# All loads on one queue in the order of need, with tile-contiguous tokens and a new instruction order

## The chip, the cores and the metric

The kernel runs on one Trainium2 chip, on 8 cores. Each core computes one sequence of the batch and no core waits for another. The metric is the device time of the slowest core, in microseconds (us).

## What is computed

Input x is (8, 512, 128); `L` is a layer norm over the last axis without scale.

```
x = x + attention(L(x))   # 16 heads of 8, rotary positions, causal window of 64 back, softmax
x = x + ffn(L(x))         # 8 experts of width 256, top 2: h = silu(x W1) * (x W2), y = h W3
x = x + scan(L(x))        # state space: delta = clip(softplus(..)), 16 states, linear recurrence
x = x + ffn(L(x))         # the same experts again
```

## The kernel before

A core holds its 512 tokens in the tile `X` as 4 tiles of 128 tokens by 128 channels (tile n is `X[:, n, :]`). All five engines run straight programs without loops. A table, `SCHEDULE`, lists some 316 steps such as `rope:0`. Each engine goes through this one list and does its own part of each step that it has a part in, so the table sets the order on every engine; semaphores hold a part until its inputs are there.

The steps of the attention, for tile n (DVE is VectorE, ACT ScalarE, POOL GpSimd, PE TensorE):

- The sums of tile 0 (L322 to L324) stand ahead of the table; `stat:0` makes those of tiles 1 to 3 on DVE (L330, L333) and their inverse roots on POOL (L573, L575). It waits for the transfer of X's tiles 1 to 3.
- `xn:n`: DVE centers and scales the tile (L341), PE transposes it with the identity (L787), ACT copies it (L636). There is one buffer for the centered tile.
- `qkv:n`: PE (L798 to L800) computes q, k and the values into one PSUM bank. `rope:n`: DVE multiplies by cosines and sines (L355 to L358). `va:n`: ACT copies the values (L640).
- `stack:n`: DVE adds and splits q (L362 to L366), POOL does so for k (L583, L586). `tr:n`: PE transposes both, ACT copies them (L645). `vz:0`: POOL clears the rest of the values' tile `a_v` (L616, L617).
- `m:k`, `red:k` (k is 2n or 2n+1, half the heads): PE makes scores, DVE takes their maxima (L380, two reductions a step). `neg:n` (L385), `q2:n` (L390), `p:k`, `e:k` (ACT, L654), `v:k`, `yc:n` (L396), `y:n`, `yt:n`, `out:n` go from there to the sum into X.

Beside it the expert weights are split in a high and a low f16 part. `wh:k` on ACT (L663) makes the high part of two experts' W1, W2 or W3. `wl:k` makes the low one: steps 0 to 2 on DVE (L421), 3 to 11 on POOL in two instructions, a scaling (L592, written as `w_w<-w_w`) and a difference (L594). `norm:k` is a layer norm in three links: sums on DVE (`norm:0`, L432), root on POOL (`norm:1`, L603 and L605), centering on DVE (`norm:2`, L438). `casts:0` on DVE makes constants of the scan (L371, L373). Then come `enter`, `route`, `gates`, and per expert `up`, `split` (POOL, L556) and `down`; the scan has `decay`, `drive`, `state`, `gather`.

Loads before: SyncE's queue (SP) issues X's tile 0, `ident`, X's tiles 1 to 3, `masks`, w1, w2, four tables of the scan and w3 (L1059 to L1064). ScalarE's queue issues `qkvT`, `small`, `idents` and `projT` (L627). x lies in DRAM as (512, 128), so each row of a transfer has 512 bytes. PE works on idle data 11 times (L765) before its first transpose and waits for `ident`.

Of the kernel before, what the change touches and what calls it, by code (L numbers as in the profile page):

```python
# [100 lines left out]
v:6 v:7 casts:0 wl:10 yt:2 up:1 y:3 wh:11 out:2 split:0 split:1 up:2 gates:0 yt:3 down:0 up:3 out:3 split:2 down:1
norm:3 norm:4 up:4 down:2 split:3 norm:5 up:5 down:3 split:4 split:5 up:6 down:4 enter:1 wl:11 up:7 down:5 split:6
split:7 up:8 route:1 up:9 down:6 split:8 gates:1 up:10 down:7 split:9 split:10 norm:6 norm:7 up:11 down:8 split:11
up:12 norm:8 down:9 up:13 split:12 scan_in:0 down:10 delta_1:0 down:11 delta_2:0 up:14 parts:0 down:12 split:13
inputs_B:0 up:15 decay:0 drive:0 drive:1 split:14 down:13 state:0 state:1 decay:1 inputs_C:0 decay:2 split:15 drive:2
down:14 drive:3 decay:3 gather:0 state:2 state:3 decay:4 down:15 norm:9 norm:10 drive:4 drive:5 norm:11 decay:5
decay:6 scan_in:1 state:4 state:5 delta_1:1 drive:6 decay:7 drive:7 delta_2:1 parts:1 state:6 state:7 decay:8
inputs_B:1 gather:1 gather:2 decay:9 drive:8 drive:9 state:8 state:9 decay:10 inputs_C:1 gather:3 scan_out:0
scan_sum:0 norm:12 decay:11 drive:10 drive:11 decay:12 decay:13 norm:13 norm:14 state:10 state:11 enter:2 gather:4
decay:14 drive:12 drive:13 route:2 decay:15 state:12 state:13 gather:5 up:16 drive:14 drive:15 gates:2 up:17 gather:6  # L110
# [10 lines left out]
LOW_ON_VECTOR = (0, 1, 2)  # L121


def layers(nc, sb, psum, sem, X, K, W, M, x_in, x_out, dram, groups, loaded):
# [181 lines left out]
    with nc.Block() as block:  # L306

        @block.vector
        def _(dve):
# [33 lines left out]
            def rope(n):  # L343
# [6 lines left out]
                if n == 0:  # L350
                    dve.wait_ge(*loaded["small"])
# [200 lines left out]
        def _(pool):  # L552
# [72 lines left out]
        def _(act):  # L625
            def load(name):
                act.dma_start((K[name] if name in K else W[name])[:], dram[name]).then_inc(loaded[name][0], 16)  # L627

            for name in ("qkvT", "small", "idents", "projT"):
                load(name)  # L630
# [130 lines left out]
        def _(pe):  # L761
# [46 lines left out]
            def turned_stacks(n):  # L808
# [387 lines left out]
```

## Time and profile before

| what | us |
|---|---|
| runs | 168.65, 177.99, 167.07 (median 168.65) |
| the profiled execution | 167.72 |
| span of its slowest core (core 2) | 165.3 |
| spans of its eight cores | 162.4 to 165.3 |
| busy PE, DVE, ACT, POOL on that core | 137.9, 124.8, 88.9, 97.0 |

The span runs from the first to the last instruction of a core; the execution's time has what lies around it as well. Times in rows count from the start of the core's span. A line number of the profile is that of the kernel before.

### The profile page before, as it was taken

To read this page: it belongs to the slowest core of one execution; us is meant where nothing else is said; L and a number is where in the kernel's file an instruction comes from. 1 tells how busy PE (TensorE), PEld (TensorE's weight loads), DVE (VectorE), ACT (ScalarE), POOL (GpSimd) and SP (SyncE) were. 2 spreads that over 40 slices of the span, in tenths; PEclk is the share of its full clock that TensorE was granted. 3 is DMA by queue.
4 is the path that set the end of the run, shared out by engine and by line. 5 is a ranking of instruction groups with operands and counts; after the bars stand their busy time and mean duration, and the time that the engine had idled before them with its cause. 6 is when DMAs were issued, how large, how long until landed. Compare 5 with 4: busy or idle time off the path is not lost.

```text
span 164.7 us, 4420 instructions; the slowest of 8 cores (162.4 to 165.3 us)
## 1 busy us (share of the span) xinstructions
PE 137.9 (84%) x1672; PEld 101.5 (62%) x1673; DVE 124.8 (76%) x340; ACT 88.9 (54%) x180; POOL 97.0 (59%) x100
## 2 busy tenths in 40 slices
PE   7838997988999699999976975397787999999962
PEld 2424663664568598889865653154354778988951
DVE  3288598977657588598688999959999968786651
ACT  3013159686388356654899546435563544655540
POOL 2277111499999868959213986065436958455580
PEclk9975599999999999999999999879999999999999
DMA  3899300000000000000000000000000000001001
GB/s 111 259 307 335 144 4 2 4 4 0 4 8 0 4 0 0 4 2 4 0 0 0 4 0 0 0 6 2 0 0 0 4 0 0 4 7 31 0 0 32
DMA packets 2916, 5.29 MB, mean 32 GB/s; under 512 B 400, under 2 KB 2384, under 8 KB 2512
## 3 DMA queue, kind: packets, MB, share of 16 engines
q1 hardware_dynamic: 2320, 4.65, 8.8%
q10 hardware_dynamic: 576, 0.37, 0.8%
q8 instruction: 13, 0.21, 0.6%
q14 instruction: 7, 0.06, 0.1%
HBM read 4.76 MB, written 0.26 MB: 31 GB/s over the span
## 4 chain that ended last, share of the span: by engine, by line
PE 38%; POOL 26%; DVE 16%; ACT 8%; issue 7%; DMA 4%; SPq 0%; DVEq 0%; POOLq 0%; ACTq 0%
POOL w_w L592 8%; PE bank L924 5%; PE bank L926 5%; PE bank L925 5%; POOL m_hl L556 5%; POOL s_hc L566 4%; DVE s_hst L527 4%; DMA X<-x_dram 4%; PE bank L964 3%; DVE a_mx L380 3%; PE bank L966 3%; PE bank L965 3%; PE bank L997 3%; PE bank L1030 2%; POOL w_w3l L594 2%
## 5 line engine op out<-in xcount | busy, mean ns | idle before, releaser
L556 POOL TENSOR_TENSOR m_hl<-m_hf,m_hh 128x512 f16<-128x512 f32 x32 | 36.8, 1161 | 25.5 <-ACT m_hh L696 25.2
L467 DVE TENSOR_TENSOR m_hf<-m_su,bank 128x512 f32<-128x512 f32 x32 | 21.8, 682 | 12.5 <-ACT m_su L689 4.9
L689 ACT ACTIVATE m_su<-bank 128x512 f32<-128x512 f32 x32 | 19.1, 596 | 20.5 <-PE bank L926 20.3
L566 POOL TENSOR_TENSOR s_hc<-s_hst,s_Crep 128x512 f32<-128x512 f32 x16 | 20.2, 1273 | 15.0 <-DVE s_hst L527 14.7
L964 PE MATMUL bank<-w_w3h,m_hh 128*128 128x128 f16 x128 | 23.1, 219 | 3.1 <-DVE X L477 1.6
L997 PE MATMUL bank<-s_parts,k_sel 128*128 128x256 f16 x128 | 17.5, 276 | 8.4 <-DVE s_parts L508 3.5
L966 PE MATMUL bank<-w_w3h,m_hl 128*128 128x128 f16 x128 | 23.1, 219 | 0.0
L965 PE MATMUL bank<-w_w3l,m_hh 128*128 128x128 f16 x128 | 23.1, 219 | 0.0
L696 ACT CAST m_hh<-m_hf 128x512 f16<-128x512 f32 x32 | 19.5, 614 | 6.1 <-DVE m_hf L467 6.1
L477 DVE SCALAR_TENSOR_TENSOR X<-bank,m_gate,X 128x128 f32<-128x128 f32 x64 | 19.4, 344 | 3.3 <-PE bank L966 3.0
L745 ACT ACTIVATE s_abar<-bank,k_small 128x256 f32<-128x256 f32 x32 | 13.4, 471 | 13.1 <-PE bank L997 13.0
L997 PEld LDWEIGHTS bank<-s_parts,k_sel 128*128 128x128 f16 x128 | 11.4, 99 | 14.2 <-issue 5.3
L924 PE MATMUL bank<-m_xh,w_w1h 128*128 128x256 f16 x64 | 17.4, 273 | 1.4 <-ACT m_su L689 1.3
L924 PE MATMUL bank<-m_xh,w_w2h 128*128 128x256 f16 x64 | 17.5, 273 | 0.4 <-DVE m_hf L467 0.4
L926 PE MATMUL bank<-m_xh,w_w2l 128*128 128x256 f16 x64 | 17.4, 273 | 0.0
L925 PE MATMUL bank<-m_xl,w_w2h 128*128 128x256 f16 x64 | 17.4, 273 | 0.0
L926 PE MATMUL bank<-m_xh,w_w1l 128*128 128x256 f16 x64 | 17.4, 272 | 0.0
L925 PE MATMUL bank<-m_xl,w_w1h 128*128 128x256 f16 x64 | 17.4, 272 | 0.0
L964 PEld LDWEIGHTS bank<-w_w3h,m_hh 128*128 128x128 f16 x128 | 12.5, 98 | 5.5 <-POOL m_hl L556 3.7
L592 POOL TENSOR_SCALAR w_w<-w_w 128x512 f32<-128x512 f32 x9 | 13.5, 1495 | 0.8
L965 PEld LDWEIGHTS bank<-w_w3l,m_hh 128*128 128x128 f16 x128 | 12.5, 98 | 0.2
L966 PEld LDWEIGHTS bank<-w_w3h,m_hl 128*128 128x128 f16 x128 | 12.5, 98 | 0.0
(155 smaller groups left out, 306.1 us busy)
## 6 DMA issues: line engine op xcount, KB each, us to landing
w_w<-w_dram SPq DMA_DIRECT2D x3, 1024.0 KB, 11.5
k_sel<-sel_dram SPq DMA_DIRECT2D x1, 512.0 KB, 10.3
out_dram<-X SPq DMA_DIRECT2D x2, 128.0 KB, 1.9
w_qkvT<-qkvT_dram ACTq DMA_DIRECT2D x1, 192.0 KB, 3.1
X<-x_dram SPq DMA_DIRECT2D x1, 192.0 KB, 5.8
k_masks<-masks_dram SPq DMA_DIRECT2D x1, 128.0 KB, 5.7
w_BC<-BC_dram SPq DMA_DIRECT2D x1, 128.0 KB, 10.7
X<-x_dram SPq DMA_DIRECT2D x1, 64.0 KB, 2.9
```

The costliest lines, as they stand in the source:

```text
L467: dve.tensor_tensor(hf[:, n % 2, :], su[:, n % 2, :], v, ALU.mult).then_inc(h_ready, 1)
L556: pool.tensor_tensor(hl[:, n % 4].rearrange("p c t -> p (c t)"), hf[:, n % 2, :], hh[:, n % 4].rearrange("p c t -> p (c t)"), ALU.subtract ...
L566: pool.tensor_tensor(hc[:, k % 4], hst[:, p], Crep[:, s, :].unsqueeze(1).broadcast_to([P, 2, HT]), ALU.mult).then_inc(hc_ready, 1)
L592: pool.tensor_scalar(w, w, W_UP[n], None, ALU.mult).then_inc(w_scaled, 1)
L696: act.copy(hh[:, n % 4].rearrange("p c t -> p (c t)"), hf[:, n % 2, :]).then_inc(hh_ready, 1)
L924: pe.matmul(out, wh, xh[:, b, :], start=True, stop=False)
L925: pe.matmul(out, wh, xl[:, b, :], start=False, stop=False)
L926: return pe.matmul(out, wl, xh[:, b, :], start=False, stop=True)
L964: pe.matmul(out, hh[:, slot, c, tok], W["w3h"][:, e, c, :], start=(c == 0), stop=False)
L965: pe.matmul(out, hh[:, slot, c, tok], W["w3l"][:, e, c, :], start=False, stop=False)
L966: ins = pe.matmul(out, hl[:, slot, c, tok], W["w3h"][:, e, c, :], start=False, stop=(c == HC - 1))
L997: ins = pe.matmul(bank[:, j, :], K["sel"][:, g * P:(g + 1) * P], parts[:, s, part, low, :], start=(low == 0), stop=(low == 1))
```

## The change

1. Loads: ScalarE issues none. SP issues X's tile 0, `first`, X's tile 1, X's tiles 2 and 3, `second`, then w1, w2, the scan's tables and w3 as before. `first` is one tile of 594 floats a partition with `qkvT`, `ident` and the parts of `small`; `second` has 512 floats with `mask_q`, `mask_k`, the two short identities and `projT`. PE waits for `first` before its first transpose and for `second` at `tr:0`.
2. x and the output lie in DRAM as (128, 4, 128), so a partition's tiles are contiguous: rows of 512 bytes for one tile, 1024 for two. The host brings them into and out of that form.
3. `stat:1` makes the sums of tile 1, `stat:2` those of tiles 2 and 3, each with its own transfer and its own root on POOL. Both stand ahead of `xn:1`.
4. The table is new in nearly all rows; the work in it is the same.

```diff
 SCHEDULE = """
-xn:0 qkv:0 va:0 stat:0 rope:0 xn:1 qkv:1 stack:0 tr:0 xn:2 rope:1 m:0 va:1 va:2 qkv:2 vz:0 xn:3 m:1 stack:1 tr:1 red:0
+xn:0 qkv:0 stat:1 stat:2 xn:1 qkv:1 rope:0 stack:0 va:0 vz:0 tr:0 xn:2 rope:1 va:1 m:0 xn:3 va:2 stack:1 wh:0 red:0
...
+STATS = ((0,), (1,), (2, 3))
...
             def stat(k):
 
-                dve.wait_ge(x_rest, 16)
-                for t in range(1, NT):
+                dve.wait_ge((x_second, x_rest)[k - 1], 16)
+                for t in STATS[k]:
                     dve.bn_stats(ast[:, t, :], X[:, t, :]).then_inc(stats_ready, 1)
...
             def center(n):
 
-                dve.wait_ge(arstd_ready, min(n, 1) + 1)
+                dve.wait_ge(arstd_ready, min(n, 2) + 1)
...
             def root_of(k):
 
-                those = slice(0, 1) if k == 0 else slice(1, NT)
+                those = slice(STATS[k][0], STATS[k][-1] + 1)
...
         @block.scalar
         def _(act):
-            def load(name):
-                act.dma_start((K[name] if name in K else W[name])[:], dram[name]).then_inc(loaded[name][0], 16)
-
-            for name in ("qkvT", "small", "idents", "projT"):
-                load(name)
...
             keep_busy(bank[0][:], 11)
-            pe.wait_ge(*loaded["ident"])
+            pe.wait_ge(*loaded["first"])
...
-            sp.dma_start(X[:, 0:1, :], xin[:, 0:1, :]).then_inc(x_first, 16)
-            load("ident")
-            sp.dma_start(X[:, 1:NT, :], xin[:, 1:NT, :]).then_inc(x_rest, 16)
-            for group in ("masks", "w1", "w2", "s", "w3"):
+            sp.dma_start(X[:, 0:1, :], x_in[:, 0:1, :]).then_inc(x_first, 16)
+            load("first")
+            sp.dma_start(X[:, 1:2, :], x_in[:, 1:2, :]).then_inc(x_second, 16)
+            sp.dma_start(X[:, 2:NT, :], x_in[:, 2:NT, :]).then_inc(x_rest, 16)
+            for group in ("second", "w1", "w2", "s", "w3"):
                 load(group)
...
-    maps = [{"x_dram": np.ascontiguousarray(a["L0_attn_a_x"][c]), **shared} for c in range(CORES)]
+    maps = [{"x_dram": np.ascontiguousarray(a["L0_attn_a_x"][c].reshape(NT, P, C).transpose(1, 0, 2)), **shared}
+            for c in range(CORES)]
```

DVE before, from the centering of tile 0 (`a_xn`) to that of tile 2. `a_st` and `a_mv` are the sums, `a_rot_cos` and `a_rot_sin` are `rope:0`, `a_rot` and `a_qs` `stack:0`:

```order
L341 TENSOR_SCALAR a_xn<-X,a_mv,a_rstd 128x128
L330 BN_STATS a_st<-X 128x6 x3
L333 BN_AGGR a_mv<-a_st 128x2 x3
L355 TENSOR_TENSOR a_rot_cos<-bank,k_small 128x256
L357 TENSOR_TENSOR a_rot_sin<-bank,k_small 128x32x4
L358 TENSOR_TENSOR a_rot_sin<-bank,k_small 128x32x4
L341 TENSOR_SCALAR a_xn<-X,a_mv,a_rstd 128x128
L362 TENSOR_TENSOR a_rot<-a_rot_cos,a_rot_sin 128x256
L363 TENSOR_TENSOR a_qs<-a_rot_cos,a_rot_sin 128x32x8
L366 TENSOR_TENSOR a_qs<-a_rot,a_qs 128x16x8
L341 TENSOR_SCALAR a_xn<-X,a_mv,a_rstd 128x128
```

The same stretch of DVE after:

```order
L345 TENSOR_SCALAR a_xn<-X,a_mv,a_rstd 128x128
L334 BN_STATS a_st<-X 128x6
L337 BN_AGGR a_mv<-a_st 128x2
L334 BN_STATS a_st<-X 128x6 x2
L337 BN_AGGR a_mv<-a_st 128x2 x2
L345 TENSOR_SCALAR a_xn<-X,a_mv,a_rstd 128x128
L359 TENSOR_TENSOR a_rot_cos<-bank,k_first 128x256
L361 TENSOR_TENSOR a_rot_sin<-bank,k_first 128x32x4
L362 TENSOR_TENSOR a_rot_sin<-bank,k_first 128x32x4
L366 TENSOR_TENSOR a_rot<-a_rot_cos,a_rot_sin 128x256
L367 TENSOR_TENSOR a_qs<-a_rot_cos,a_rot_sin 128x32x8
L370 TENSOR_TENSOR a_qs<-a_rot,a_qs 128x16x8
```

The sums of tile 1 have become a pair of their own, and the centering of tile 1 moved from behind `rope:0` to ahead of it; `xn:2` follows as before.

DVE before, from `red:3` to `stack:3` (`a_mx` is a step of maxima, `a_qs<-a_mx` `neg:1`, L421 the `wl` steps, `a_q2T` `q2:1`):

```order
L380 TENSOR_REDUCE a_mx<-bank 128x4 x2
L385 TENSOR_SCALAR a_qs<-a_mx 128x16
L421 SCALAR_TENSOR_TENSOR w_w1l<-w_w,w_w1h 128x512
L421 SCALAR_TENSOR_TENSOR w_w2l<-w_w,w_w2h 128x512
L390 COPY a_q2T<-psT 128x512
L380 TENSOR_REDUCE a_mx<-bank 128x4 x2
L362 TENSOR_TENSOR a_rot<-a_rot_cos,a_rot_sin 128x256
L363 TENSOR_TENSOR a_qs<-a_rot_cos,a_rot_sin 128x32x8
L366 TENSOR_TENSOR a_qs<-a_rot,a_qs 128x16x8
```

DVE after, from `red:3` to `wl:1`:

```order
L383 TENSOR_REDUCE a_mx<-bank 128x4 x2
L388 TENSOR_SCALAR a_qs<-a_mx 128x16
L366 TENSOR_TENSOR a_rot<-a_rot_cos,a_rot_sin 128x256
L367 TENSOR_TENSOR a_qs<-a_rot_cos,a_rot_sin 128x32x8
L370 TENSOR_TENSOR a_qs<-a_rot,a_qs 128x16x8
L393 COPY a_q2T<-psT 128x512
L383 TENSOR_REDUCE a_mx<-bank 128x4 x2
L424 SCALAR_TENSOR_TENSOR w_w2l<-w_w,w_w2h 128x512
```

`stack:3` moved up behind `neg:1`; `wl:0` moved out of the piece, to ahead of `rope:3`.

DVE after, from `yc:1` to `norm:0` (L435); L374 and L376 are `casts:0`, the last L383 is `red:7`, `X<-X,psT` are `out:0` and `out:1`:

```order
L399 COPY a_yc<-bank 128x512
L393 COPY a_q2T<-psT 128x512
L383 TENSOR_REDUCE a_mx<-bank 128x4 x2
L374 TENSOR_SCALAR w_D_diag<-k_first 128x128
L376 MEMSET w_shift 128x1 x2
L416 TENSOR_TENSOR X<-X,psT 128x128
L418 BN_STATS m_st<-X 128x6
L405 RECIPROCAL a_rden<-bank 128x16
L409 TENSOR_TENSOR a_yn<-bank,a_rden 128x128
L383 TENSOR_REDUCE a_mx<-bank 128x4 x2
L416 TENSOR_TENSOR X<-X,psT 128x128
L418 BN_STATS m_st<-X 128x6
L435 BN_AGGR m_mv<-m_st 128x2 x2
```

Before, `red:7` stood directly behind `norm:0`, and `casts:0` much later, in the first experts' steps. On POOL the order around it is the same: `stack:3`, `wl:3` to `wl:6`, `norm:1`, `wl:7` to `wl:10`.

## Rows read from the trace of the kernel before

**Rows 1.** Cores: span of a core and its mean granted TensorE clock

```profile
core 2: 165.3 us, clock 0.953
...
core 5: 162.4 us, clock 0.963
...
core 7: 163.2 us, clock 0.969
```

**Rows 2.** The page, part 4: shares of the chain that ended last

```profile
PE 38%; POOL 26%; DVE 16%; ACT 8%; issue 7%; DMA 4%; SPq 0%; DVEq 0%; POOLq 0%; ACTq 0%
POOL w_w L592 8%; PE bank L924 5%; PE bank L926 5%; PE bank L925 5%; POOL m_hl L556 5%; POOL s_hc L566 4%; DVE s_hst L527 4%; DMA X<-x_dram 4%; PE bank L964 3%; DVE a_mx L380 3%; PE bank L966 3%; PE bank L965 3%; PE bank L997 3%; PE bank L1030 2%; POOL w_w3l L594 2%
```

**Rows 3.** Timeline of POOL, core 2: start, duration, engine, line, operation [idle before <-releaser]

```profile
12.35 2.60 POOL L617 MEMSET a_v<- 128x2944 f32 x1
...
31.51 1.51 POOL L592 TENSOR_SCALAR w_w<-w_w 128x512 f32<-128x512 f32 x1
...
42.66 0.22 POOL L603 TENSOR_SCALAR m_spread<-m_mv 128x2 f32<-128x2 f32 x1
```

**Rows 4.** Timeline of POOL, its first L592: core 5, then core 7

```profile
28.91 1.51 POOL L592 TENSOR_SCALAR w_w<-w_w 128x512 f32<-128x512 f32 x1
...
28.30 1.51 POOL L592 TENSOR_SCALAR w_w<-w_w 128x512 f32<-128x512 f32 x1
```

**Rows 5.** Timeline of SP, core 2: issues of loads

```profile
1.17 0.42 SPq L1059 DMA_DIRECT2D k_ident<-ident_dram  x1
1.64 0.43 SPq L1063 DMA_DIRECT2D X<-x_dram  x1
```

**Rows 6.** DMA issues, core 2: queue, count, KB each, us from issue to landing

```profile
w_qkvT<-qkvT_dram ACTq DMA_DIRECT2D x1, 192.0 KB, 3.4
X<-x_dram SPq DMA_DIRECT2D x1, 192.0 KB, 6.5
k_masks<-masks_dram SPq DMA_DIRECT2D x1, 128.0 KB, 7.1
...
X<-x_dram SPq DMA_DIRECT2D x1, 64.0 KB, 2.9
```

**Rows 7.** Timeline of DVE, core 2, 8 to 13 us

```profile
8.16 0.68 DVE L330 BATCH_NORM_STATS2 a_st<-X 128x6 f32<-128x128 f32 x3 [2.51 <-DMA X<-x_dram]
...
9.61 0.28 DVE L358 TENSOR_TENSOR a_rot_sin<-bank,k_small 128x128 f32<-128x128 f32 x1
...
12.30 2.72 DVE L341 TENSOR_SCALAR a_xn<-X,a_mv,a_rstd 128x128 f32<-128x128 f32 x1
```

**Rows 8.** Timeline of DVE, core 5, 5 to 9 us

```profile
5.98 0.68 DVE L330 BATCH_NORM_STATS2 a_st<-X 128x6 f32<-128x128 f32 x3
...
8.93 0.34 DVE L341 TENSOR_SCALAR a_xn<-X,a_mv,a_rstd 128x128 f32<-128x128 f32 x1
```

**Rows 9.** Timeline of TensorE's weight loads, core 2: the first transpose

```profile
5.76 0.18 PEld L787 LDWEIGHTS psT<-k_ident,a_xn 128*128 128x128 f32 x1 [0.59 <-issue]
```

**Rows 10.** Timeline of DVE, core 2, 27 to 31 us

```profile
27.66 0.69 DVE L421 SCALAR_TENSOR_TENSOR w_w1l<-w_w,w_w1h 128x512 f16<-128x512 f32 x1
...
29.20 1.28 DVE L380 TENSOR_REDUCE a_mx<-bank 128x4 f32<-128x512 f32 x2
...
30.39 0.41 DVE L362 TENSOR_TENSOR a_rot<-a_rot_cos,a_rot_sin 128x256 f32<-128x256 f32 x1
```

**Rows 11.** Timeline of ACT, core 2: `wh:3`

```profile
28.80 0.63 ACT L663 ACTIVATE w_w1h<-w_w 128x512 f16<-128x512 f32 x1
```

**Rows 12.** Timeline of DVE, core 2, 35 to 53 us

```profile
35.64 0.69 DVE L396 COPY a_yc<-bank 128x512 f32<-128x512 f32 x1 [0.94 <-PE bank L879]
...
41.31 0.25 DVE L432 BATCH_NORM_AGGREGATE m_mv<-m_st 128x2 f32<-128x6 f32 x2
...
52.25 0.67 DVE L371 TENSOR_SCALAR w_D_diag<-k_ident,k_small 128x128 f32<-128x128 f32 x1
```

**Rows 13.** Windows, 98 to 112 us, core 2, then 7 (PE, PEld, DVE, ACT, POOL busy; clock)

```profile
98.00:112.00 14.00, 9.17 (x67) 5.38 (x68) 11.95 (x25) 7.06 (x18) 5.71 (x5) 0.88 0.01 2
...
98.00:112.00 14.00, 9.77 (x67) 5.67 (x65) 10.79 (x21) 6.34 (x16) 5.37 (x5) 0.76 0.01 2
```

More of the change, by code:

```diff
@@ L101 @@
[L101 to L110, printed above, removed]
@@ new lines @@
+qkv:2 m:1 tr:1 qkv:3 rope:2 red:1 neg:0 stack:2 q2:0 m:2 red:2 tr:2 wl:0 p:0 m:3 e:0 wh:1 rope:3 red:3 neg:1 p:1 v:0
+stack:3 q2:1 m:4 va:3 red:4 v:1 wl:1 e:1 wh:2 wh:3 wh:4 e:2 tr:3 p:2 m:5 yc:0 red:5 neg:2 e:3 y:0 p:3 yt:0 wh:5 wh:6
+wh:7 wl:2 v:2 v:3 wh:8 yc:1 e:4 wl:3 q2:2 red:6 casts:0 m:6 out:0 wl:4 y:1 p:4 m:7 red:7 yt:1 wd:0 wl:5 out:1 norm:0
+neg:3 p:5 v:4 q2:3 wl:6 yc:2 fill:0 v:5 p:6 norm:1 wh:9 e:5 wh:10 e:6 norm:2 wh:11 fill:1 y:2 enter:0 e:7 wl:7 wl:8
+p:7 route:0 up:0 yt:2 yc:3 v:6 v:7 wl:9 wl:10 out:2 up:1 y:3 gates:0 split:0 up:2 split:1 yt:3 down:0 up:3 down:1
@@ new lines @@
+out:3 split:2 split:3 norm:3 up:4 down:2 norm:4 norm:5 up:5 down:3 split:4 split:5 up:6 wl:11 down:4 enter:1 up:7
+split:6 down:5 route:1 up:8 split:7 down:6 up:9 down:7 norm:6 split:8 split:9 up:10 gates:1 up:11 norm:7 split:10
+down:8 norm:8 up:12 split:11 down:9 split:12 scan_in:0 up:13 down:10 delta_1:0 down:11 delta_2:0 up:14 parts:0 down:12
+split:13 inputs_B:0 up:15 decay:0 drive:0 down:13 drive:1 split:14 decay:1 inputs_C:0 state:0 state:1 decay:2 drive:2
+down:14 drive:3 split:15 decay:3 state:2 state:3 gather:0 down:15 norm:9 drive:4 drive:5 norm:10 norm:11 decay:4
@@ L350, in rope @@
                 if n == 0:
-                    dve.wait_ge(*loaded["small"])
+                    dve.wait_ge(*loaded["first"])
                 dve.wait_ge(qkv_up, n + 1)
@@ L665, in scan_weights @@
             def scan_weights(k):
-                act.wait_ge(*loaded["small"])
+                act.wait_ge(*loaded["first"])
                 act.wait_ge(wd_up, 1)
@@ L812, in turned_stacks @@
                 if n == 0:
-                    pe.wait_ge(*loaded["idents"])
+                    pe.wait_ge(*loaded["second"])
                     pe.wait_ge(stacks_made, 3)
@@ L1095, in build @@
         K = {n: keep("k_" + n, list(s), dt) for n, s, dt in (
-            ("ident", (P, P), F32), ("idents", (P, 2, P), U16), ("masks", (P, 2, 2, P), U16), ("small", (P, SMALL), F32), ("sel", (P, G * P), F16), ("selT", (P, SUBS * QUARTER), F32),)}
+            ("first", (P, FIRST), F32), ("second", (P, SECOND), F32), ("sel", (P, G * P), F16),
+            ("selT", (P, SUBS * QUARTER), F32),)}
         W = {n: keep("w_" + n, list(s), F32) for n, s in (
-            ("qkvT", (P, 3 * C)), ("projT", (P, C)), ("w1", (P, E, HID)), ("w2", (P, E, HID)),
+            ("w1", (P, E, HID)), ("w2", (P, E, HID)),
             ("w3", (P, E, HC, C)), ("xd", (RANK, 2, P)), ("BC", (P, 2, P)))}
@@ L1107, in build @@
         groups = {
-            "ident": ("ident",), "qkvT": ("qkvT",), "small": ("small",), "idents": ("idents",), "masks": ("masks",),
-            "projT": ("projT",), "w1": ("w1",), "w2": ("w2",), "w3": ("w3",), "s": ("xd", "BC", "sel", "selT"),
+            "first": ("first",), "second": ("second",), "w1": ("w1",), "w2": ("w2",), "w3": ("w3",), "s": ("xd", "BC", "sel", "selT"),
         }
```

85 lines of the change are left out of this document (41 added, 44 removed).

## The prediction

> **What bounds the kernel now.** I read the cores first, then the shares of the chain that ended last, then what starts that chain, and then the front of two cores side by side. The reader is to see three things.
>
> First, the eight cores run the same program and differ by up to 2.9 us in span: core 2, the slowest, takes 165.3 us, core 5 takes 162.4 and core 7 takes 163.2 [rows 1]. The profiled execution took 167.72 us, so 2.4 us lie around the span of core 2. The other runs shown took 168.65 (their median), 167.07 and 177.99; I forecast against 167.72, which is 0.6% below that median.
>
> Second, the chain is 26% POOL and its largest single line is L592 [rows 2], the scaling that begins each `wl` step. On core 2 POOL starts its first one at 31.51, right behind its half of `stack:3`, and goes from one `wl` to the next until `norm:1` at 42.66 [rows 3]. From the first L592 on, the cores agree: core 2 needs 165.3 − 31.51 = 133.8 us to its end and core 5 162.4 − 28.91 = 133.5 [rows 1, 3, 4]. So what is gained before the first L592 is nearly all gained at the end.
>
> Third, where that front differs. X's tiles 1 to 3 come in one transfer of 192 KB. It is issued at 1.64 and takes 6.5 us on core 2 [rows 5, 6]; DVE sat idle 2.51 us and starts their sums at 8.16, on core 5 at 5.98 [rows 7, 8]. The difference of 2.18 us is 31.51 − 28.91 = 2.60 at the first L592 [rows 3, 4].
>
> **The change part by part.**
>
> *Transfers.* Before, X's rest stands third on SP's queue behind `ident`, with four transfers of ScalarE beside it (`qkvT`, `small`, `idents`, `projT`). Now the order is X tile 0 (64 KB), `first` (128 x 594 floats, 304 KB), tile 1 (64 KB), tiles 2 and 3 (128 KB), `second` (256 KB), then the weights as before. An issue takes SP 0.42 to 0.43 us and the next starts some 0.47 us later [rows 5], so tile 1 is issued at 1.64 and tiles 2 and 3 at 2.11. By the nearest rows, a transfer takes between 2.9 us (X tile 0) and 7.1 us (`masks`) from issue to landing [rows 6]: tiles 2 and 3 land between 5.0 and 9.2. What stands ahead of their end falls from X 256 KB, `ident` 64 and a share of 361 KB on the other queue to 560 KB in all, in rows of 512 to 2376 bytes; I take 6.0, what core 5 had.
>
> What that is worth: tile 1's sums no longer wait for tiles 2 and 3, and the centering `xn:1` is now ahead of `rope:0`. I take core 5's front for all cores: −2.6 us at the first L592 of core 2. If tiles 2 and 3 land at 8.1 as now, DVE does their sums (0.68 and 0.31 us), `xn:1`, whose root POOL has long made, and `rope:0`, some 0.7 us later than on core 5 (that is −1.9). At 9.2 it is −0.8. If the transfers cost nothing, DVE finds its `rope:0` bound by TensorE's QKV of tile 0, which began at the same time on both cores: −2.9.
>
> `first` replaces `ident` as what TensorE's first transpose waits for, and has the bytes of `ident`, `qkvT` and `small` together; `qkvT`, the largest of them, took 3.4 us [rows 6]. TensorE needs it at 5.76, where the transpose's weights are loaded (until then it waits for the centered tile) [rows 9], and `first`, issued at 1.17 [rows 5], has 4.6 us for it. I cost it at 0; the cover is those 4.6 us against 2.9 to 7.1, so at worst it is +2.5.
>
> The Trainium skill (DMA: Bandwidth & Descriptors, "Issuing engines are not separate DMA queues") says that transfers started by different engines run on the same 16 DMA engines and interleave, and that issuing from several saves only the sequencer's time. By it, leaving ScalarE's queue changes no rate and costs tiles 2 and 3 their later issue, 0.47 us, which the sum can do without, as the wait ends behind other work either way.
>
> ScalarE loses four issues, all ahead of a table load that nothing waits for: 0. Both stores go out in rows of 1024 bytes and not of 512. The last one ends the span, and its landing may shrink a little: I take −0.1 as an estimate, between 0 and the 0.3 by which loads of one size differ in landing.
>
> *`stack:3` ahead of `wl:1`, `q2:1` and `red:4`.* On DVE `wl:0`, `wl:1`, `q2:1` and `red:4` stand between `neg:1` and `stack:3`, from 27.66 to 30.39, 2.7 us [rows 10]. After, only `wl:0` is still done ahead of it (now before `rope:3`), some 0.6 us of its 0.69, as such steps overlap a little. So POOL's k half and the first L592 come up to 2.1 us earlier. It also needs `wh:3` of ScalarE, which ran at 28.80 and took 0.63 [rows 11], 2.1 us before L592, and which now follows `wh:1`, `e:1` and `wh:2`: that leaves about nothing to spare, so 2.1 is the most.
>
> *What this gain meets next.* Behind four `wl` steps stands `norm:1`, for which POOL waits on DVE's `norm:0`. POOL came to it at 42.66 and `norm:0` (two aggregates from 41.31, 0.25 us) was done at 41.56 [rows 3, 12]: 1.1 us to spare. POOL arrives 2.1 us earlier now, while on DVE `red:7` (the pair of reductions, 1.28 us) and `casts` (0.67) have moved ahead of `norm:0` and `wl:0` has moved out of the stretch: −0.6 + 1.2 + 0.6 = +1.2. If every idle gap in that stretch stays, `norm:0` is done at 42.8 on the old clock of core 2 and the whole 2.1 is gone: 0. If the longest of them, 0.94 before `yc:1` [rows 12], is filled by one of the steps that moved up, it is done at 41.9, and POOL starts `norm:1` 0.8 earlier than it did. If the new places cost DVE nothing at all, −2.1. I take −0.7, near the middle one, since TensorE hands out the inputs of these steps in nearly the old order.
>
> *The rest of the order.* After `norm:1` the rows are the same with neighbours exchanged (`down:7` ahead of `up:10`, `inputs_B:1` ahead of `parts:1`, `drive:14` behind `up:17`). I find no engine that gains or loses work: 0, between −1 and +1.
>
> *Eight cores.* If all have the front of core 5, the slowest is the one with the longest rest. Core 7 needs 163.2 − 28.30 = 134.9 us behind its first L592, core 2 133.8 [rows 1, 3, 4]. From that, +0.6, between 0 and +1.1.
>
> The sum against the profiled execution: 165.3 − 2.6 (front) − 0.7 (order, net) − 0.1 (stores) + 0.6 (slowest of eight) = 162.5, and 2.4 around it: **164.9 us**, 1.7% under 167.72.
>
> **The rivals.**
>
> *The order gives all of it.* Two things speak for it: DVE's idle gaps, and the race at `xn:2`. That centering took 2.72 us on core 2, where core 5's `xn:1` took 0.34 [rows 7, 8]; it started at 12.30 beside POOL's memset of `a_v`, which began at 12.35 and ran 2.60 [rows 3], and it ended with it. After, `xn:1` no longer stands between `rope:0` and `stack:0`, so DVE may reach `xn:2` first. Then it takes some 0.34 us, `rope:1` waits only for TensorE, and the k half of `stack:1` comes about 0.8 us earlier. The order that the rule below gives is this one. With it and the full 2.1: 165.3 − 2.6 − 2.1 − 0.8 − 0.1 + 0.6 + 2.4 = 162.7; with the 2.1 alone 163.5. Against it: POOL's steps between move up by as much, and the two starts are 0.05 us apart, so a tenth decides it.
>
> The Trainium skill (SBUF — State Buffer, "Who interferes with whom") says that VectorE in a two-port mode and GpSimd exclude each other for a whole instruction, and that whichever issues first blocks the other. By it the 2.7 us are a lost race, not a slow instruction. The trace agrees in that the centering ends with the memset.
>
> *The front's gain is paid back later.* Core 7 was 3.2 us ahead of core 2 at the first L592 and 2.1 at the end. Between 98 and 112 us its granted clock was 0.76, core 2's 0.88 [rows 13]: more of that stretch at the lower of the two levels, 1.2 and not 2.4 GHz, with TensorE busy 9.77 and 9.17 of 14 us. If all cores pay that (1.1 in place of the 0.6) and `norm:0` eats the order's gain, the time is 165.3 − 2.6 − 0.1 + 1.1 + 2.4 = 166.1, and with +0.4 from the reordered rest 166.5.
>
> *`first` is late, and the kernel is slower.* One transfer of 304 KB now holds the identity, and nothing on TensorE starts without it. If it takes the 7.1 us of `masks`, it lands at 8.3. The transpose of tile 0 starts 2.5 us later than at 5.76. On core 5 `rope:0` is over when `xn:1` starts at 8.93; it would end near 11.4, where core 2 had 9.9 [rows 7, 8], and TensorE stands idle as long as it did on core 2, so that the way from there to the first L592 is core 2's 21.6 us and not core 5's 20.0. The order's 0.7 remains: 165.3 + 1.5 − 0.7 − 0.1 + 0.6 + 2.4 = 169.0. It decides from a landing of about 7 us on; up to 5.8 it costs nothing. Against it: `qkvT`, with 192 of its 304 KB, took 3.4 us beside three others.
>
> *The loads do not land sooner.* Then the front is −1.9 and the time 165.6; this is an end of the forecast and no case of its own.
>
> **How the numbers follow.** The forecast, 164.9, has 0.45, with its own range 163.6 to 166.3. The whole gain of the order (162.7 to 163.5) has 0.30, the payback (166.1 to 166.5) 0.17, the late `first` (169.0) 0.08. A difference of 2% is about what a measurement of this kernel can tell from no change: that is below 164.4 and above 171.1. Faster by over 2%: nearly all of the second case, 0.27, and the lower part of the forecast, 0.08, so 0.35. Slower by over 2% needs the late `first` and a loss in the reordered rest as well: 0.04. Within 2%: 0.61. The range leaves out the fastest end of the second case and the slowest case: 162.3 to 167.9.
>
> **What would show it.** In the profile of the changed kernel: X's tiles 2 and 3 landing by 6.5 us on all cores, and cores that differ by less than 1.5 us at the first L592; that L592 between 26 and 28.5 us; TensorE's first transpose at 5.9 as before; an idle time of POOL before L603 (`norm:1`) of 0.5 to 2 us, put down to DVE's aggregate, which is the step that takes the order's gain; some 134 to 135 us from the first L592 to the end, plus that idle time. I would be wrong if the first transpose waits for `first`, if POOL does not wait at `norm:1`, or if the rest behind it changes by more than 1 us.

## The result and the profile after

The changed kernel takes 163.75 us (median of 4 runs, 161.71 to 164.54), the kernel before 168.32 in the same job (168.65 and 167.07 among them). The ratio is 0.973, 95% interval 0.967 to 0.979: 2.7% faster. Executions fall into a faster and a slower state (the 177.99 us of the kernel before is of the slower one), and every ratio here compares fast runs alone. The forecast was 164.9, which is 1.1 us too high; it gave "within 2%" a chance of 0.61, and what came, faster by over 2%, had 0.35.

The profiled execution took 163.97. Span and mean granted clock of each core (answers to [rows 1]):

```profile
core 0: 162.2 us, clock 0.968
core 1: 158.6 us, clock 1.000
core 2: 159.0 us, clock 0.989
core 3: 158.7 us, clock 0.998
core 4: 159.2 us, clock 0.989
core 5: 159.0 us, clock 0.999
core 6: 161.0 us, clock 0.979
core 7: 158.5 us, clock 1.000
```

Most cores gained 5 us and more: the median core went from 164.4 to 159.0. The slowest gained 3.2, from 165.3 to 162.2. Two questions follow: where do the 5 us come from, and what holds core 0? The page's shares of the chain that ended last (answers to [rows 2]) have changed hands:

```profile
PE 46%; DVE 27%; issue 9%; POOL 8%; ACT 7%; DVEq 0%; POOLq 0%; ACTq 0%
```

POOL had 26% and now has 8: of its L592, which stood on the chain nine times and took 8% of the span, one is left there (1.51 us at 63.21). The timeline of POOL on core 1 says why (answers to [rows 3]; L592 and L603 keep their numbers):

```profile
24.55 0.54 POOL L586 TENSOR_TENSOR a_ks<-a_rot,a_ks 128x128 f16<-128x128 f32 x1 [1.00 <-DVE a_rot L366]
25.96 1.53 POOL L592 TENSOR_SCALAR w_w<-w_w 128x512 f32<-128x512 f32 x1 [0.87 <-ACT w_w1h L658]
...
38.14 0.23 POOL L603 TENSOR_SCALAR m_spread<-m_mv 128x2 f32<-128x2 f32 x1 [0.68 <-DVE m_mv L435]
```

The first L592 starts at 25.96 and now waits 0.87 us for ScalarE's `wh:3`; at `norm:1` POOL waits 0.68 us for DVE. On all eight cores both waits are there, with the first L592 between 25.94 and 28.39.

The transfers (DMA issues: queue, count, KB, us from issue to landing; answers to [rows 6]; first core 0, then core 5, the slowest for each):

```profile
k_first<-first_dram SPq DMA_DIRECT2D x1, 297.0 KB, 4.4
X<-x_dram SPq DMA_DIRECT2D x2, 64.0 KB, 3.1
X<-x_dram SPq DMA_DIRECT2D x1, 128.0 KB, 4.1
```

```profile
k_first<-first_dram SPq DMA_DIRECT2D x1, 297.0 KB, 4.7
X<-x_dram SPq DMA_DIRECT2D x2, 64.0 KB, 3.5
X<-x_dram SPq DMA_DIRECT2D x1, 128.0 KB, 5.0
```

On the eight cores tiles 2 and 3 are there 3.9 to 5.0 us after their issue, where the 192 KB took 6.5 on core 2. And TensorE's first transpose, on core 5:

```profile
5.85 0.33 PE L782 MATMUL psT<-k_first,a_xn 128*128 128x128 f32 x1 [0.27 <-DMA k_first<-first_dram]
```

### The profile page after: what moved, and what is told of

Same layout as the page of the kernel before. It is cut to its first block, busy times and chain, and to the rows that moved or that the text cites. A ratio compares the mean times of both kernels' runs of the same rounds, so it can differ in the third digit from the quotient of the medians.

```text
span 162.2 us, 4416 instructions; the slowest of 8 cores (158.5 to 162.2 us)
## 1 busy us (share of the span) xinstructions
PE 136.1 (84%) x1671; PEld 100.7 (62%) x1673; DVE 129.3 (80%) x340; ACT 89.2 (55%) x180; POOL 98.2 (61%) x102
## 4 chain that ended last, share of the span: by engine, by line
PE 46%; DVE 27%; issue 9%; POOL 8%; ACT 7%; DVEq 0%; POOLq 0%; ACTq 0%
DVE s_hst L530 6%; PE bank L912 6%; PE bank L914 5%; PE bank L913 5%; PE bank L815 3%; DVE bank L518 3%; PE bank L760 3%; PE bank L952 3%; POOL s_hc L569 3%; DVE m_hf L470 3%; POOL m_hl L559 3%; PE bank L871 3%; PE bank L954 3%; PE bank L953 3%; DVE X L480 3%
## 5 line engine op out<-in xcount | busy, mean ns | idle before, releaser
L740 ACT ACTIVATE s_abar<-bank,k_first 128x256 f32<-128x256 f32 x32 | 13.4, 470 | 11.6 <-PE bank L985 11.4
L592 POOL TENSOR_SCALAR w_w<-w_w 128x512 f32<-128x512 f32 x9 | 13.5, 1495 | 1.6 <-ACT w_w1h L658 0.9
```

## A ruler for the runs

POOL's first L592 cuts a core's span into a front and a rest. Each profile gives eight cores, and the rest is so regular that it can be read like a ruler. All numbers are us, over the eight cores of the profiled execution:

| kernel | first L592: lowest, median, highest | from there to the end: lowest, median, highest |
|---|---|---|
| before | 28.30, 30.41, 31.51 | 133.3, 133.9, 134.9 |
| new loads, old table | 27.58, 28.33, 28.77 | 132.8, 134.3, 134.8 |
| old loads, new table | 28.25, 29.06, 30.70 | 132.8, 132.9, 134.8 |
| new loads, new table to `up:0` only | 25.90, 26.69, 28.54 | 133.9, 134.1, 135.2 |
| changed kernel | 25.94, 26.48, 28.39 | 132.4, 132.6, 134.6 |
| memset later | 24.23, 24.89, 26.74 | 132.4, 132.4, 134.5 |

Seven cores of the changed kernel need 132.4 to 132.7 us for the rest and core 0 needs 134.6. That one number, 2.0 us, is a single event, and it comes back in other kernels to the hundredth. From the end of `split:16` (POOL's `m_hl`) to that of `split:24` core 0 takes 22.38 us, the others 20.37 to 20.39. Timelines of the two cores there (core 0, then core 1):

```profile
121.08 1.16 POOL L559 TENSOR_TENSOR m_hl<-m_hf,m_hh 128x512 f16<-128x512 f32 x1 [0.33 <-ACT m_hh L691]
121.09 1.20 DVE L83 TENSOR_TENSOR m_pick<-k_first,m_idx 128x32 f32<-128x32 f32 x1
...
123.74 1.16 POOL L559 TENSOR_TENSOR m_hl<-m_hf,m_hh 128x512 f16<-128x512 f32 x1 [1.50 <-ACT m_hh L691]
123.79 1.15 DVE L93 TENSOR_TENSOR m_pick<-m_pick,m_w 128x32 f32<-128x32 f32 x1
```

```profile
119.46 0.19 DVE L83 TENSOR_TENSOR m_pick<-k_first,m_idx 128x32 f32<-128x32 f32 x1
119.46 1.21 POOL L559 TENSOR_TENSOR m_hl<-m_hf,m_hh 128x512 f16<-128x512 f32 x1 [0.34 <-ACT m_hh L691]
...
121.15 0.19 DVE L93 TENSOR_TENSOR m_pick<-m_pick,m_w 128x32 f32<-128x32 f32 x1
...
121.55 1.16 POOL L559 TENSOR_TENSOR m_hl<-m_hf,m_hh 128x512 f16<-128x512 f32 x1 [0.88 <-ACT m_hh L691]
```

The reader is to see a DVE instruction of 32 columns that takes 0.19 us on core 1 and 1.20 on core 0. It ends with POOL's `m_hl`, and the starts differ by 0.01 us. I call this a race: two instructions of different engines start close together, and the one that comes second lasts until the first is done. Having lost it, core 0 loses the next one too; in seven kernels here 16 cores lost the first, and all 16 lost the second. Before, `route:2` stood ahead of `state:12`, away from that `m_hl`, and its two `m_pick` took 0.19 us on all cores.

The same race stands at `route:0` in the changed kernel, and there all eight cores lose it twice. Core 1 (POOL's row holds two `m_hl`, the second from 51.61):

```profile
50.50 2.26 POOL L559 TENSOR_TENSOR m_hl<-m_hf,m_hh 128x512 f16<-128x512 f32 x2
50.67 1.03 DVE L93 TENSOR_TENSOR m_pick<-m_pick,m_w 128x32 f32<-128x32 f32 x1
51.74 1.06 DVE L94 TENSOR_TENSOR m_gate<-m_pick 128x16 f32<-128x16 f32 x1
```

In the kernel before these take 0.19 and 0.17 us. What this costs at the end was not tried by itself.

## The experiments

The first three split the change. Of the table a diff shows only the piece around what moved.

**New loads, old table** (`e1`). The change's loads, layout and three groups of sums, with the table of before:

```diff
 xn:0 qkv:0 va:0
-stat:0
+stat:1 stat:2
 rope:0 xn:1 qkv:1 stack:0 tr:0
```

> The new loads and layout with the old table of the order (tile 1's sums, tiles 2 and 3's sums and xn:1 all stand behind rope:0 as before). Theory (the front gives what the loads bring, the rest of the order gives some 2 us more): X tiles 2 and 3 landed by 7.2 us on all cores, the first L592 on the slow cores 2 to 2.6 us earlier than core 2's 31.51, a difference to the kernel before of -1.5 to -2.6 us (ratio 0.985 to 0.991). Rival A (all is in the loads): ratio 0.973 as the changed kernel. Rival B (the loads do nothing, the old wait was not the bound): 1.00.

166.03 us, ratio 0.990 (0.987 to 0.994). The front did what was expected: the latest core's first L592 came 2.7 us earlier, the median one 2.1. But the rest took 134.3 us on the median core, 0.4 more than before. From 98 to 112 us core 3 shows it (granted clock is the third number from the end):

```profile
98.00:112.00 14.00, 9.78 (x67) 5.66 (x66) 10.80 (x22) 6.45 (x16) 5.36 (x5) 0.76 0.01 2
```

Before, this clock was 0.88 on seven cores and 0.76 on core 7 alone [rows 13]; here it is 0.76 to 0.81 on six of eight. So of 2.7 us 1.7 are left at the end. The payback that the prediction had as a rival exists under the old table.

**Old loads, new table** (`e2`), `stat:0` where `stat:1` stands in the new table:

```diff
-xn:0 qkv:0 va:0 stat:0 rope:0 xn:1 qkv:1
+xn:0 qkv:0 stat:0 xn:1 qkv:1 rope:0
```

> The old loads and layout with the new table of the order (the sums of tiles 1 to 3 together where the sums of tile 1 stand in the new table, ahead of rope:0). Theory (the table's front hands out what the loads bring and its rest gains 2 us at the scan seam): first L592 at 28.5 to 30, as X's rest lands at 8 on some cores and now stops DVE ahead of rope:0 as well; the state steps' 1.5 us and the later 0.5 are kept; ratio 0.98 to 0.99. Rival A (all is in the loads): 1.00 or above, since the sums now hold up rope:0. Rival B (all is in the order): 0.973.

166.75 us, ratio 0.995 (0.991 to 0.998), a smaller gain than the theory's 0.98 to 0.99: its first L592 came about where it said (median 29.1), and the rest is as short as in the changed kernel on the median core (132.9), but one core of the profiled execution loses the race at `m_pick` and another has a clock of 0.88 from 98 to 112 us. Neither "all loads" nor "all order" holds: 1.0% and 0.5% alone, 2.7% together. I read this so: the table's front needs loads that land early, since its sums now stand ahead of `rope:0`, and the loads need a table that does not pay back.

**The front alone** (`e3`), the steps behind `up:0` in their old order:

```diff
-p:7 route:0 up:0 yt:2 yc:3 v:6 v:7 wl:9
+p:7 route:0 up:0 wl:9 yc:3 v:6 v:7 wl:10
```

> New loads, new table up to up:0, and behind it the steps in the old order. Theory (the order behind norm:1 gains 2 us of its own, 1.5 of them where the second half of the scan begins): 1.5 to 2 us slower than the changed kernel, that is ratio 0.982 to 0.986 to the kernel before, with POOL idle over 5 us again at its state step near 103 us. Rival (my prediction's term, the rest of the order is worth 0 and the 2 us come from the clock, or from how the cores fell): ratio 0.973 to 0.976, as the changed kernel.

165.52 us, ratio 0.987 (0.981 to 0.993): 1.4% over the changed kernel, just past the theory's 0.982 to 0.986. The rest takes 134.1 us in place of 132.6. So the order behind the front, which the prediction had at 0, gives 1.5 us to a typical core. The payback is all but gone here, with the old order behind the front: 0.76 from 98 to 112 us on core 3 alone, 0.88 on the others. So it takes the old front as well, and why is open. At the second half of the scan TensorE waits (core 2 of the kernel before, then core 5 of this one, then core 1 of the changed one):

```profile
105.80 1.01 PE L997 MATMUL bank<-s_parts,k_sel 128*128 128x256 f16 x4 [3.46 <-DVE s_parts L508]
```

```profile
101.31 1.01 PE L985 MATMUL bank<-s_parts,k_sel 128*128 128x256 f16 x4 [3.46 <-DVE s_parts L511]
```

```profile
101.25 0.60 PE L985 MATMUL bank<-s_parts,k_sel 128*128 128x256 f16 x4 [0.72 <-DVE s_parts L511]
```

The idle time falls from 3.46 to 0.72 us, and the same four matmuls take 0.60 and not 1.01: in the old order they ran at the lower of TensorE's two levels, right after that idle time (granted clock 0.50 from 102 to 104 us on this core 5). All eight cores have this before and in this kernel, none in the changed one.

This says where the 5 us of the median core come from, each kernel by its one profiled execution: 164.4 us before, 162.7 with the new loads, 161.0 with the new front as well, 159.0 with the whole table. The slowest cores gain less: 165.3, 163.4, 162.6, 162.2.

**The seam alone** (`e5`), four steps back where they stood:

```diff
-inputs_B:1 decay:7 parts:1 state:6 state:7 gather:1 gather:2 inputs_C:1 decay:8 decay:9
+decay:7 parts:1 state:6 state:7 decay:8 inputs_B:1 gather:1 gather:2 inputs_C:1 decay:9
```

> The changed kernel with inputs_B:1, gather:1, gather:2 and inputs_C:1 back behind decay:8, where they stood before. Theory (this move alone is the 1.5 us that the scan seam gained): TensorE idle about 3 us on s_parts near 101 us, 1.2 to 1.6 us slower than the changed kernel, ratio to the kernel before 0.981 to 0.983. Rival (the seam's gain is from the earlier state steps or from the clock): under 0.4 us slower, ratio 0.973 to 0.976.

166.07 us, ratio 0.982 (0.974 to 0.990), where the theory had it, with TensorE idle 2.35 us and not about 3; but the interval still touches the changed kernel's, so the times alone do not prove it. The ruler takes it apart. Cores 2 and 6, whose granted clock stayed at 1.00 from 94 to 108 us, need 133.2 for the rest: the wait itself costs 0.7. Cores 4 and 5, at 0.88, need 134.8: 1.6 more. Cores 0, 1 and 3, at 0.88 and with the lost race at `m_pick` (22.39 us from `split:16` to `split:24`), need 136.8 to 137.0: another 2.0. Core 7, at 0.76, needs 136.1. Windows of cores 6 and 4:

```profile
94.00:108.00 14.00, 9.24 (x77) 5.67 (x77) 12.89 (x26) 8.29 (x21) 5.68 (x6) 1.00 0.01 2
```

```profile
94.00:108.00 14.00, 9.88 (x68) 5.74 (x72) 11.29 (x24) 7.34 (x20) 5.48 (x5) 0.88 0.00 1
```

The Trainium skill (TensorE: Matmul & The Clock Gate, "What's actually happening") says that a clock gate ahead of the array passes half or all of the pulses, by how busy TensorE has been. The trace agrees as far as it goes: TensorE was idle 2.35 us on core 6 and 2.36 on core 4, and only core 4 fell, as five others did. What decides between two such cores is open.

**The clearing of `a_v` later** (`e4`). `xn:2` was slow before and it is slow after; this tries the cause:

```diff
-stack:0 va:0 vz:0 tr:0 xn:2 rope:1 va:1 m:0 xn:3 va:2 stack:1 wh:0
+stack:0 va:0 tr:0 xn:2 rope:1 va:1 m:0 xn:3 va:2 stack:1 vz:0 wh:0
```

> The changed kernel with POOL's memset of a_v (vz:0) moved behind its part of stack:1. Theory (the centering xn:2 takes 2.7 us because it shares its time with that memset, and the way to the first L592 runs through it): xn:2 takes 0.35 us, the k half of stack:1 comes 0.5 to 1 us earlier, the first L592 up to 0.8 us earlier; a part of it is lost at norm:1, so -0.3 to -0.8 us on the changed kernel (ratio 0.968 to 0.971). Rival A (xn:2 is slow by itself): 2.7 us again and no change. Rival B (the memset only meets another DVE instruction): xn:2 short, another one over 2 us, no change in time.

161.53 us, ratio 0.964 (0.959 to 0.968), the fastest kernel of the study. The changed kernel's core 1, and then this one's:

```profile
10.16 2.71 DVE L345 TENSOR_SCALAR a_xn<-X,a_mv,a_rstd 128x128 f32<-128x128 f32 x1
...
10.20 2.60 POOL L617 MEMSET a_v<- 128x2944 f32 x1
```

```profile
10.30 0.33 DVE L345 TENSOR_SCALAR a_xn<-X,a_mv,a_rstd 128x128 f32<-128x128 f32 x1
...
13.23 2.60 POOL L617 MEMSET a_v<- 128x2944 f32 x1
```

The centering takes 0.33 us, the first L592 comes at 24.2 where it came at 25.9, and the memset meets a `TENSOR_REDUCE` of DVE at 13.2, which takes its usual 1.28 us for two. All 1.7 us arrive at the end (158.6 us for core 1 of the changed kernel, 156.7 here), more than the 0.3 to 0.8 expected: `norm:0` moved up as much as POOL did, and the idle time at `norm:1` is 0.68 us again. I had reckoned as if a gain that meets a wait were lost in it; it is lost only if the one waited for stands still.

**`stack:3` back on DVE** (`e12`), behind `q2:1`, `red:4` and `wl:1`:

```diff
-stack:3 q2:1 m:4 va:3 red:4 v:1 wl:1 e:1
+q2:1 m:4 va:3 red:4 v:1 wl:1 stack:3 e:1
```

> The changed kernel with stack:3 back behind q2:1, red:4 and wl:1 on DVE. Prediction's term (the move brings the first L592 up to 2.1 us earlier and norm:1 takes back all but 0.7): first L592 1.3 to 2.1 us later than in the changed kernel, no idle time of POOL ahead of norm:1, and 0.4 to 0.8 us at the end, ratio 0.975 to 0.978. Rival A (nothing is given back that the later order would not have taken): 1.3 to 2.1 us at the end, ratio 0.981 to 0.986. Rival B (ScalarE's wh:3 sets the first L592, not stack:3): first L592 at the same time, 0.973.

168.83 us, ratio 1.009 (1.005 to 1.013), 3.7% over the changed kernel: all expectations are missed. TensorE's timeline on core 0:

```profile
29.15 0.23 PE L810 MATMUL bank<-k_second,a_qs 128*128 128x128 f16 x1 [2.52 <-DVE a_qs L370]
```

In the new table TensorE's next steps want the q half of `stack:3`, not only POOL the k half. It stands idle 2.52 us, on core 6 as well, and there the clock falls right after; the rest takes 135.8 us:

```profile
26.00:29.00 3.00, 0.64 (x9) 0.56 (x10) 2.81 (x7) 0.25 (x1) 1.29 (x2) 1.00 0.00 0
29.00:39.50 10.50, 10.05 (x149) 6.14 (x148) 5.08 (x10) 5.31 (x10) 8.06 (x7) 0.51 0.01 2
```

The first L592 came 2.3 us later than in the changed kernel on the median core, and POOL still waits 0.68 us at `norm:1`. So this does not measure the move's worth. The nearest are the first and the third kernel: 27.58 and 25.90 on their earliest cores, 1.7 us at the first L592, and 42.70 and 42.14 at the second L592 behind `norm:1`, 0.6. They differ by the whole new front and not by `stack:3` alone. The run shows that a step taken back alone in a new order is another order, not the old one.

**`norm:0` ahead of `red:7` and `casts:0`** (`e6`):

```diff
-q2:2 red:6 casts:0 m:6 out:0 wl:4 y:1 p:4 m:7 red:7 yt:1 wd:0 wl:5 out:1 norm:0
+q2:2 red:6 m:6 out:0 wl:4 y:1 p:4 m:7 yt:1 wd:0 wl:5 out:1 norm:0 red:7 casts:0
```

> The changed kernel with red:7 and casts:0 behind norm:0 on DVE. Theory (POOL's 0.68 us of idle ahead of norm:1 is the whole price that the new place of red:7 and casts asks): the idle goes to 0, but neg:3 and the steps behind casts come 1.3 to 1.9 us later on DVE; the end moves by -0.7 to 0. Rival (the steps behind need red:7 more than norm:1 needs norm:0): 0.5 to 1.3 us slower than the changed kernel. Prediction's term (the stretch cannot be repaired by order): the time stays within 0.3 us.

163.59 us, ratio 0.975 (0.969 to 0.982), no difference from the changed kernel. The wait is gone:

```profile
37.25 0.23 POOL L603 TENSOR_SCALAR m_spread<-m_mv 128x2 f32<-128x2 f32 x1
```

and cores 5 and 7 need 131.4 us for the rest, 1.2 less. But on four of eight cores the granted clock fell between 94 and 102 us, which it did on none of the changed kernel's, and they need 132.7 to 133.0; cores 2 and 3 lose the race at `m_pick` and need 133.3. The gain is there on undisturbed cores and eaten on the others.

**`route:2` earlier** (`e7`), behind `drive:13` as before:

```diff
-enter:2 drive:13 decay:15 state:12 state:13 up:16 route:2 up:17
+enter:2 drive:13 route:2 decay:15 state:12 state:13 up:16 up:17
```

> The changed kernel with route:2 back behind drive:13, where it stood before. Theory (core 0 is the slowest as DVE's two short m_pick instructions there start within 0.02 us of POOL's m_hl and take 1.2 us in place of 0.19, which costs it 3.6 us from 119 to 126): with the steps between moved, the two starts part or meet on other cores; the spread of the eight cores' spans falls below 2 us, and the time by 0 to 2 us. Rival (core 0's lag has another cause, its longer stretch at the lower clock): core 0 stays 3 us over the others and the time is the same within 0.5 us.

163.90 us, ratio 0.979 (0.973 to 0.985): no gain. No core loses the race at `route:2`, and the spans lie within 1.3 us (160.0 to 161.3), as the theory said. But `state:12` comes 1.2 us later and every core needs 133.3 to 133.5 in place of 132.4 to 132.7. The race costs 2.0 us where it is lost, the way around it 0.8 everywhere.

**A wait in place of the race** (`e9`): POOL holds `split:16` until `m_pick` is done.

```diff
                 pick_experts(dve, chained, M, K["iota"], b, gap_ready)
+                dve.sem_inc(picked, 1)
...
+                if n == 16:
+                    pool.wait_ge(picked, 3)
```

> The changed kernel with one wait more: POOL's m_hl of step split:16 waits until DVE's m_pick of route:2 is done. In the changed kernel both start within 0.02 us of each other; where POOL wins, DVE's m_pick takes 1.2 us and the second one 1.15, and that core loses 2 us from split:16 to split:24 (22.4 in place of 20.4 us). Theory (that race, lost on one to four of eight cores, is what makes the slowest core of many executions): no core takes over 20.6 us there, m_pick at 0.2 us on all cores, POOL pays 0.25 us that nothing waits for; the spread of the cores comes from the front and the granted clock alone, and the time falls by 0.8 to 2 us, ratio 0.961 to 0.969. Rival A (the slow stretch has another cause and the m_pick is only seen in it): 22.4 us on some cores again, 0.973. Rival B (the wait costs what it saves, as in the kernel with route:2 moved back): 0.975 to 0.98.

165.73 us, ratio 0.990 (0.986 to 0.994), 1.7% over the changed kernel: the theory's number is missed, and the wait costs over twice what rival B allowed. DVE on core 1:

```profile
119.91 0.19 DVE L83 TENSOR_TENSOR m_pick<-k_first,m_idx 128x32 f32<-128x32 f32 x1
120.35 0.69 DVE L472 TENSOR_TENSOR m_hf<-m_su,bank 128x512 f32<-128x512 f32 x1 [0.24 <-DVE m_pick L83]
...
122.04 1.15 DVE L94 TENSOR_TENSOR m_gate<-m_pick 128x16 f32<-128x16 f32 x1
```

`m_pick` is safe at 0.19 us. But the semaphore's increment is an instruction of DVE, and the next one waits 0.24 us; moved by that, `m_gate`, one instruction further on, starts 0.04 us behind the next `m_hl` and takes 1.15 in place of 0.17, now on all eight cores; at `route:3` it does so again (1.02). The increment costs at the other `route` steps as well (0.4 us from `split:11` on).

**Both edits, and all three** (`e10`, `e11`): the later memset with this wait, and with `norm:0` first too.

> The memset of a_v behind stack:1 and the wait of POOL on m_pick together. Theory (two lost races, one on every core in the front worth 1.6 us, one on a few cores worth 2 us): the first L592 between 24.2 and 26.7 us, 132.5 us from there to the end on all cores but for those with a stretch at the lower clock near 96 us; ratio 0.950 to 0.960, under both single edits. Rival (the slowest core is set by the clock, so that the two gains overlap): 0.961 to 0.965, as the memset alone.

> The same two edits and red:7 and casts:0 behind norm:0 on DVE. Theory (from the first L592 to the end the kernel with this move alone took 1.2 us less on undisturbed cores, 131.3 in place of 132.5, but four of eight cores had a stretch at the lower clock near 96 us, which cost them 1.5): wl0 to end 131.3 on some cores; with half the cores in that stretch the slowest gains nothing, and the ratio is within 0.004 of the kernel with two edits. Rival (the low stretches fall at random and not by this move): 0.7% faster than the kernel with two edits.

163.20 us (0.973, 0.970 to 0.977) and 162.87 us (0.972, 0.967 to 0.977). The first misses both its theory and its rival; the second is within 0.004 of it, as its theory said. Both keep the early front (medians 24.31 and 23.93) and both carry the wait's 2.5 us, 134.9 for the rest at the least in the first. The third edit takes 1.0 off where the clock held (133.9, one core); on seven of eight cores it fell near 93 us.

**More idle work for TensorE** (`e8`):

```diff
-stat:2 xn:1 qkv:1 rope:0 stack:0 va:0 vz:0 tr:0 xn:2
+stat:2 xn:1 fill:2 qkv:1 rope:0 stack:0 va:0 vz:0 tr:0 fill:3 xn:2
```

> The changed kernel with two more rounds of TensorE's idle work (fill:2 behind xn:1, fill:3 behind tr:0), whose results nobody reads. Theory of the clock (core 0's lag of 1 to 1.5 us at the first L592 and core 6's of 2 is their stretch at the lower granted clock near 10 and 15 us): with TensorE busier there no core shows that stretch, all cores start their first L592 by 27 us and the time falls by 0.5 to 1.5 us. Rival A (the lag is not of the clock): no change. Rival B (the fill itself stands in TensorE's way): 0.3 to 1 us slower.

163.41 us, ratio 0.973 (0.968 to 0.979): no change. Four of eight cores fell below full clock in the front, as in the changed kernel, and the undisturbed ones start their first L592 at 25.93 to 26.26, as there. Idle work in these two places did not keep the clock up in this execution. The rest takes 134.0 to 134.4 us on six of its cores: four lose the race at `m_pick`, and on cores 2 and 4 the clock fell between 96 and 100 us. That the lag is not of the clock does not follow, as the clock fell here too.

## Why the prediction came out as it did

- **Transfers, −2.6.** Right in size at the first L592 of the latest core, which the loads alone bring from 31.51 to 28.77 (2.1 us on the median core); 1.7 of it reach the end under the old table. The clock has a part in it that no run separates: from 8 to 22 us it was 0.63 on four cores before and never under 0.76 with the new loads. The landings were later than said: 3.9 to 5.0 us behind an issue near 2.1, so up to 7.1 on core 5, not 6.5 at most. It cost little: `xn:1` starts at 7.1 to 7.8 us on all cores, where core 5 before had 8.93.
- **`first`, 0.** It has 297 KB in the profile's units, not 304, and landed 2.9 to 4.7 us after its issue. On cores 3 and 5 the first transpose did wait for it, 0.28 and 0.27 us. By my own sign ("wrong if the first transpose waits for `first`") this step missed, by 0.3 us; the slower kernel of 169.0 did not come about.
- **Order, −0.7 net.** The mechanism was right: with the new front the first L592 gained 1.7 us of the 2.1 and then waits for `wh:3`, as the 0.63 us instruction with "nothing to spare" said; `norm:1` takes 1.1 back with a wait of 0.68 us on DVE's aggregate, inside the 0.5 to 2 foretold. Net 0.6 at `norm:1` (the median core's span fell by 1.7, as the payback went too), though no run tried the move of `stack:3` alone. The working missed that TensorE wants `stack:3` as well, and that the new front ends the payback.
- **The race at `xn:2`.** I left it as a tenth of a us undecided. It was lost on all eight cores before and is lost on all eight now (2.71 us), and taking it away is worth 1.7 us. POOL's row for the large memset starts 0.04 us behind the centering's, but the small memset just ahead of it (L616, 0.31 us) had begun 0.13 us before the centering.
- **The rest of the order, 0 within 1.** This is the step that failed: 1.5 us on a typical core, and 1.4% of the time between the third kernel and the changed one. I compared which steps were exchanged, and named `inputs_B:1`, without reading what TensorE waits for there: 3.5 us on `s_parts`, before on every core, with the lower clock right behind it. The sign for this was a rest of 134 to 135 us plus the wait at `norm:1`; it is 132.6 on the median core.
- **Slowest of eight, +0.6.** Mis-sized the other way, and the sign "cores that differ by less than 1.5 us at the first L592" missed as well (2.5). The slowest core stands 3.2 us over the median. Of core 0's lag 2.0 are the lost race at `m_pick` and 1.1 its front, with a granted clock of 0.63 from 8 to 22 us. The prediction had neither the race nor the clock in this term.
- **Around the span, 2.4.** It was 1.8.

So 164.9 came near 163.75 in part by luck. The sum has a typical core at 161.9 us and the slowest 0.6 above it; the profile has 159.0 and 3.2. A typical core 2.9 too slow and a lag 2.6 too small nearly cancel. Of the 2.9, 1.5 are the order behind the front, 0.3 the first L592 (26.8 by the sum, 26.5 on the median core) and 0.3 what `norm:1` takes back; some 0.8 I cannot assign. The payback rival described the new loads under the old table; under the new one the granted clock held from 98 to 112 us on all cores.

## What to carry over

Read every place where a new order exchanges neighbours by what the waiting engine waits for there; "the same steps" is no reason for 0. With several cores on one program, split each core's span at an anchor and compare the pieces: much of what looks like noise between cores came apart into events of fixed price. The small shift tried here (the wait ahead of `split:16`) did not remove the collision of two engines but moved it; look at what the shifted instructions meet next, and where possible move the long instruction away, as with the memset.

## What the runs showed of the hardware

- A DVE `tensor_tensor` of 32 columns with both inputs in SBUF takes 0.19 us alone, and 1.03 to 1.20 when POOL's `m_hl` starts 0.01 to 0.18 us ahead; it ends with `m_hl`. Where the starts were recorded as equal, DVE kept its 0.19 and POOL took 1.21 in place of 1.16. DVE's `m_hf`, with one input in PSUM, took 0.65 to 0.69 beside the same `m_hl`. The Trainium skill (SBUF — State Buffer, "Who interferes with whom") says that a VectorE instruction with two SBUF inputs contends with a GpSimd one that reads SBUF, and that one with at most one SBUF input does not, as long as it is outside the two-port modes; the rows agree.
- The front's granted clock goes with much of a core's first L592. In the kernel with the memset later: 24.2 to 24.6 us at 1.00 from 8 to 22 us, 25.2 to 25.7 at 0.88, 26.7 at 0.76. It is not all: core 6 of the changed kernel, at 0.76 but with its fall later (0.57 from 14 to 22 us), began at 28.39, after core 0 with 0.63 and 27.59, and one core of the kernel with `route:2` earlier began at 27.51 at a clock of 1.00. The changed kernel's cores 1 and 0:

```profile
8.00:22.00 14.00, 9.47 (x123) 6.10 (x122) 12.71 (x30) 5.75 (x11) 7.01 (x9) 1.00 0.75 249
```

```profile
8.00:22.00 14.00, 11.62 (x102) 8.12 (x102) 11.42 (x27) 4.37 (x9) 7.07 (x9) 0.63 0.74 249
```

- It stays open why on the same program one core's clock falls in the front and another's does not, and why it falls between 92 and 102 us. With the move of `red:7` and `casts:0` it did so on four and seven of eight cores; in the changed kernel, and in those with the later memset, with `route:2` earlier, with idle work, with the wait, and with memset and wait together, it did on none to two. Just before its fall TensorE stood idle three times on core 2 of the kernel with idle work (0.93, 0.46 and 0.55 us from 93 to 96.1 us), and the same three idle times stand on core 1 of the changed kernel, whose clock held. A version without the race at `m_pick` and without the cost of an increment on DVE was not tried.
